# Recommendation tower: one-hot operands read from PSUM, eight tables looked up by products, and a new order at the end

## The edit

The wanted ids, spread by TensorE over the partitions, stay in PSUM and are read there by VectorE and ScalarE, from a bank for each; the copy to SBUF by ScalarE goes. TensorE passes the high part of each table through PSUM in chunks of up to four slices, and VectorE subtracts chunk by chunk from there. Table 12 is gathered now (72 gathers); the table of ten slices that stays is the fourth. ScalarE makes two one-hots of a table of eight slices and three of ten, instead of one. Five tables have a buffer instead of four, and the loads of W1's rows are split differently. At the end, tile 3's transpositions and products come ahead of layer 2 of tile 2, whose accumulators lie in other banks.

```diff
-    picks = [2, 9, 11, 14, 17, 19, 23, 12, 18]
+    picks = [2, 9, 11, 18, 14, 17, 19, 23]
...
-    ON_ACT = [1] * NPK
+    ON_ACT = [3 if n == 10 else 2 for n in RS]
+    CH = 4
+    CHUNKS = [[(r, min(r + CH, n)) for r in range(0, n, CH)] for n in RS]
...
-        ident_r = sb("ident_r", [F, F], F32R)
+        ident_r = sb("ident_r", [P, P], F32R)
...
-        TB = 4
-        WB = 3
-        wanted = sb("wanted", [KP, WB, B])
+        TB = 5
...
-        l2_acc = [mlp[:, e, 2 * P:3 * P] for e in range(2)]
-        l3_acc = mlp[0:1, 0, 3 * P:4 * P]
+        wanted_dve, wanted_act = gram[0:KP, 0, :], gram[0:KP, 1, :]
+        passed = [gram[0:KP, 2 + n, :].rearrange("p (r d) -> p r d", d=D) for n in range(2)]
+        l2_acc = [[tp[:, e, 0:P] if t == NT - 2 else mlp[:, e, 2 * P:3 * P] for e in range(2)] for t in range(NT)]
+        l3_acc = [tp[0:1, 0, P:2 * P] if t == NT - 2 else mlp[0:1, 0, 3 * P:4 * P] for t in range(NT)]
...
+        def chunks(u):
+            return sum(len(c) for c in CHUNKS[:u])
...
-            load_table(2)
-            load_table(3)
+            for u in range(2, TB):
+                load_table(u)
...
-            n, step = 0, len(parts) // (NPK - TB) 
+            n = 0
             for u in range(TB, NPK):
+                step = 12 if u == TB else 6
                 load_wz(n, n + step)
...
VectorE, for each table u
-                dve.wait_ge(wanted_ready, u + 1)
+                dve.wait_ge(ids_spread_dve, u + 1)
                 if u >= 2:
                     dve.wait_ge(selected, u - 1)
                 for r in range(RS[u] - ON_ACT[u]):
-                    nc.vector.tensor_scalar(onehot[:, u % 2, r, :], wanted[:, u % WB, :], row_no[RS[u]][0:KP, r:r + 1],
+                    nc.vector.tensor_scalar(onehot[:, u % 2, r, :], wanted_dve, row_no[RS[u]][0:KP, r:r + 1],
                                             None, ALU.is_equal).then_inc(onehot_dve, 1)
-                dve.wait_ge(hi_ready, u + 1)
-                nc.vector.tensor_tensor(tab_lo[:, u % 2, 0:RS[u]], table[:, u % TB, 0:RS[u]],
-                                        tab_hi[:, u % 2, 0:RS[u]].bitcast(F32), ALU.subtract).then_inc(lo_ready, 1)
+                for n, (r, r1) in enumerate(CHUNKS[u]):
+                    dve.wait_ge(hi_passed, chunks(u) + n + 1)
+                    nc.vector.tensor_tensor(tab_lo[:, u % 2, r:r1], table[:, u % TB, r:r1],
+                                            passed[(chunks(u) + n) % 2][:, 0:r1 - r], ALU.subtract).then_inc(lo_ready, 1)
...
ScalarE
-            def spread(u):
...
-                nc.scalar.copy(wanted[:, u % WB, :], gram[0:KP, u % 4, :]).then_inc(wanted_ready, 1)
...
-                    nc.scalar.activation(onehot[:, u % 2, r, :], wanted[:, u % WB, :], ACT.Abs,
+                    nc.scalar.activation(onehot[:, u % 2, r, :], wanted_act, ACT.Abs,
...
TensorE
             def layer1(t):
-                if t:
-                    pe.wait_ge(y_copied, t)
-                    pe.wait_ge(h2_ready[1], t)
+                seen = min(t, NT - 2)
+                if seen:
+                    pe.wait_ge(y_copied, seen)
+                    pe.wait_ge(h2_ready[1], seen)
...
             def spread(u):
-                if u >= 4:
-                    pe.wait_ge(wanted_ready, u - 3)
-                nc.tensor.matmul(gram[:, u % 4, :], ident_r[:, picks[u] - 1:picks[u]].to_broadcast([F, P]), idsT[:],
-                                 start=True, stop=True).then_inc(ids_spread, 1)
+                one = ident_r[0:F, picks[u] - 1:picks[u]].to_broadcast([F, KP])
+                if u:
+                    pe.wait_ge(onehot_dve, made(u, False))
+                nc.tensor.matmul(wanted_dve, one, idsT[:], start=True, stop=True).then_inc(ids_spread_dve, 1)
+                if u:
+                    pe.wait_ge(apart_ready, made(u, True))
+                nc.tensor.matmul(wanted_act, one, idsT[:], start=True, stop=True).then_inc(ids_spread_act, 1)
+            def pass_high(u, n):
+                r, r1 = CHUNKS[u][n]
+                done = chunks(u) + n
+                if done >= 2:
+                    pe.wait_ge(lo_ready, done - 1)
+                nc.tensor.matmul(passed[done % 2][:, 0:r1 - r], ident_r[0:KP, 0:KP], tab_hi[:, u % 2, r:r1],
+                                 start=True, stop=True).then_inc(hi_passed, 1)
+            spread(0)
             for u in range(NPK):
...
                 pe.wait_ge(hi_ready, u + 1)
+                for n in range(2):
+                    pass_high(u, n)
                 for r in range(RS[u]):
...
                     nc.tensor.matmul(mlp[:, u % 2, :], tab_hi[:, u % 2, r, :], onehot[:, u % 2, r, :],
                                      start=(r == 0), stop=False)
-                pe.wait_ge(lo_ready, u + 1)
+                if u + 1 < NPK:
+                    spread(u + 1)
+                for n in range(2, len(CHUNKS[u])):
+                    pass_high(u, n)
                 for r in range(RS[u]):
+                    if r % CH == 0:
+                        pe.wait_ge(lo_ready, chunks(u) + r // CH + 1)
...
the end, on TensorE (VectorE and ScalarE follow the same order)
             layer1(2)
-            transposes(3, [2, 3])
+            transposes(3, [2, 3, 4, 5])
+            products(3)
             layer2(2)
-            transposes(3, [4])
+            layer1(3)
             layer3(2)
-            transposes(3, [5])
-            products(3)
-            layer1(3)
             layer2(3)
             layer3(3)
```

More of the change, by code:

```diff
@@ L145, in dlrm_tower_kernel @@
         lo_ready = sem("lo_ready")
-        ids_spread = sem("ids_spread")
-        wanted_ready = sem("wanted_ready")
+        ids_spread_dve = sem("ids_spread_dve")
+        ids_spread_act = sem("ids_spread_act")
+        hi_passed = sem("hi_passed")
         apart_ready = sem("apart_ready")
@@ L233, in load_table @@
                 if u >= TB:
-                    sp.wait_ge(lo_ready, u - TB + 1)
+                    sp.wait_ge(lo_ready, chunks(u - TB + 1))
                 src = tables[picks[u] - 1].rearrange("(p r) d -> p r d", r=RS[u])
@@ L341, in layer2 @@
                 eng.wait_ge(l2_full[e], t + 1)
-                relu(h2[:, e, :], l2_acc[e], cols[:, N1T + e:N1T + e + 1]).then_inc(h2_ready[e], 1)
+                relu(h2[:, e, :], l2_acc[t][e], cols[:, N1T + e:N1T + e + 1]).then_inc(h2_ready[e], 1)
             return transposes, products, layer1, layer2
@@ L359, in _ @@
                     dve.wait_ge(ident_ready, 1)
-                    nc.vector.tensor_copy(ident_r[:], ident[0:F, 0:F]).then_inc(idsT_ready, 1)
+                    nc.vector.tensor_copy(ident_r[:], ident[:]).then_inc(idsT_ready, 1)
                 last = nc.vector.tensor_copy(Wz[:, g, :], zeros[:])
@@ L387, in layer3 @@
                 nc.vector.tensor_copy(y[:, :, t].rearrange("o (m j) -> o j m", j=GS),
-                                      l3_acc.rearrange("o (j m) -> o j m", j=GS)).then_inc(y_copied, 1)
+                                      l3_acc[t].rearrange("o (j m) -> o j m", j=GS)).then_inc(y_copied, 1)
             products(0)
@@ L445, in one_hot @@
                     act.wait_ge(selected, u - 1)
-                act.wait_ge(wanted_ready, u + 1)
+                act.wait_ge(ids_spread_act, u + 1)
                 rs = range(RS[u] - ON_ACT[u], RS[u])
                 for r in rs:
-                    nc.scalar.activation(onehot[:, u % 2, r, :], wanted[:, u % WB, :], ACT.Abs,
+                    nc.scalar.activation(onehot[:, u % 2, r, :], wanted_act, ACT.Abs,
                                          bias=row_neg[RS[u]][0:KP, r:r + 1]).then_inc(apart_ready, 1)
@@ L460, in place @@
                                mlp[:, u % 2, :].rearrange("d (t b) -> d t b", b=P)).then_inc(placed, 1)
-            spread(0)
-            spread(1)
             high_part(0)
@@ L468, in _ @@
                     high_part(u + 1)
-                if u + 2 < NPK:
-                    spread(u + 2)
                 if u >= 1:
@@ L490, in _ @@
             layer1(2)
-            transposes(3, [2, 3])
+            transposes(3, [2, 3, 4, 5])
+            products(3)
             layer2(2)
-            transposes(3, [4, 5])
-            products(3)
             layer1(3)
@@ L548, in layer2 @@
                             pe.wait_ge(h1_ready[n // 2], t + 1)
-                        last = nc.tensor.matmul(l2_acc[e], W2s[:, n, e * P:(e + 1) * P], h1[:, n, :],
+                        last = nc.tensor.matmul(l2_acc[t][e], W2s[:, n, e * P:(e + 1) * P], h1[:, n, :],
                                                 start=(n == 0), stop=(n == N1T - 1))
@@ L555, in layer3 @@
                     pe.wait_ge(h2_ready[e], t + 1)
-                    last = nc.tensor.matmul(l3_acc, cols[:, N1T + N2T + e:N1T + N2T + e + 1],
+                    last = nc.tensor.matmul(l3_acc[t], cols[:, N1T + N2T + e:N1T + N2T + e + 1],
                                             h2[:, e, :], start=(e == 0), stop=(e == N2T - 1))
@@ L567, in spread @@
```

(11 more changed lines are left out.)

## The computation

```python
e = jnp.stack([tbl_0[ids[:, 0]], ..., tbl_25[ids[:, 25]]], axis=1)      # (512, 26, 128)
sd = jnp.einsum('bfd,bd->bf', e, dense)
ss = jnp.einsum('bfd,bgd->bfg', e, e)
z = jnp.concatenate([dense, sd, ss[:, iu, ju]], axis=1)                  # pairs with f < g
h = jnp.concatenate([z, dense], axis=1)
h = jnp.maximum(h @ W_top1 + b_top1, 0.0)      # 607 -> 512
h = jnp.maximum(h @ W_top2 + b_top2, 0.0)      # 512 -> 256
y = h @ W_top3                                 # 256 -> 1
```

## Baseline

| | us |
|---|---|
| time, median of three runs (128.23 to 130.05) | 129.44 |
| time of the profiled execution | 127.26 |
| its span | 125.5 |
| PE busy | 102.6 |
| DVE busy | 75.2 |
| ACT busy | 65.0 |
| POOL busy | 77.1 |
| last product of the table stage (L591) ends | 53.5 |
| last subtraction for a low part (L374) ends | 49.2 |
| last gather (L288) is issued | 98.4 |
| products of tile 3 (L521) begin | 106.1 |

### Profiler output for the unedited kernel

How to read it: one execution, slowest core, us unless ns; L and a number is a source line. 1 busy time by engine, 2 the same in 40 slices (tenths; PEclk the granted TensorE clock), 3 DMA queues, 4 the chain that set the end, 5 groups by cost and what they waited for, 6 DMA issues and landing times.

```text
span 125.5 us, 2596 instructions
## 1 busy us (share of the span) xinstructions
PE 102.6 (82%) x990; PEld 85.3 (68%) x990; DVE 75.2 (60%) x198; ACT 65.0 (52%) x146; POOL 77.1 (61%) x78
## 2 busy tenths in 40 slices
PE   0779999999798599969036999979998997943993
PEld 0447768768585478759033999959995995933980
DVE  6399899699989798002964049750894133085111
ACT  7288479874657899032943048540872042084021
POOL 4889888778887789777778787878787500000000
PEclk9999999999999999999975699999999999999599
DMA  3999999796972221121212122212121200000000
GB/s 98 265 244 236 269 216 216 191 245 147 231 195 83 81 60 42 42 60 50 55 50 63 47 64 46 63 42 67 43 68 44 61 1 0 5 0 0 5 0 1
DMA packets 5105, 11.59 MB, mean 92 GB/s; under 512 B 1770, under 2 KB 2290, under 8 KB 5044
## 3 DMA queue, kind: packets, MB, share of 16 engines
q1 hardware_dynamic: 2916, 6.96, 21.9%
q0 software_dynamic: 2176, 4.46, 14.4%
HBM read 11.41 MB, written 0.00 MB: 91 GB/s over the span
## 4 chain that ended last, share of the span: by engine, by line
PE 49%; SPq 17%; DMA 13%; DVE 10%; issue 6%; ACT 4%; ACTq 0%
PE gram L521 13%; DMA table<-in_tbl_dram 13%; PE mlp L538 13%; SPq L243 10%; PE mlp L549 6%; PE tp L510 5%; SPq L237 4%; PE mlp L587 4%; DVE Wdb L321 4%; PE mlp L591 4%; DVE Z L321 4%; PE mlp L532 3%; ACT vecsT L305 2%; DVE vecsT L305 1%; PE mlp L556 1%
## 5 line engine op out<-in xcount | busy, mean ns | idle before, releaser
L288 POOL DMA_INDIRECT vecs<-in_tbl_dram,ids_all x68 | 76.1, 1119 | 21.6 <-issue 20.4
L371 DVE TENSOR_SCALAR onehot<-wanted,row_no 125x512 fp32r<-125x512 f32 x67 | 27.5, 477 | 1.6 <-ACT wanted L435 1.6
L587 PE MATMUL mlp<-onehot,tab_hi 125*128 125x512 f32 x76 | 21.5, 429 | 2.8 <-ACT vecsT L459 1.9
L587 PEld LDWEIGHTS mlp<-onehot,tab_hi 125*128 125x128 f32 x76 | 14.7, 202 | 7.8 <-ACT vecsT L459 2.6
L591 PE MATMUL mlp<-onehot,tab_lo 125*128 125x512 f32 x76 | 19.7, 404 | 0.0
L521 PE MATMUL gram<-vecsT 128*64 128x54 f32 x512 | 16.9, 231 | 3.1 <-ACT vecsT L305 2.0
L521 PEld LDWEIGHTS gram<-vecsT 128*64 128x64 f32 x512 | 16.5, 146 | 4.1 <-issue 2.4
L591 PEld LDWEIGHTS mlp<-onehot,tab_lo 125*128 125x128 f32 x76 | 15.1, 199 | 3.4
L321 DVE COPY Z<-gram 32x128 f32<-32x128 f32 (+3 forms) x32 | 9.0, 283 | 13.8 <-PE gram L521 13.3
L510 PE MATMUL tp<-ident,vecs 128*128 128x128 f32 x68 | 11.6, 300 | 6.4 <-DVE vecsT L309 5.2
L321 DVE COPY Wdb<-gram 32x128 f32<-32x128 f32 (+3 forms) x32 | 9.0, 283 | 10.9 <-PE gram L521 10.4
(11 more groups left out here) (41 smaller groups left out, 87.7 us busy)
## 6 DMA issues: line engine op xcount, KB each, us to landing
table<-in_tbl_dram SPq DMA_DIRECT2D x7, 448.0 KB
table<-in_tbl_dram SPq DMA_DIRECT2D x2, 560.0 KB
vecs<-in_tbl_dram,ids_all POOLq DMA_INDIRECT x68, 3.1
W2s<-in_W_top_dram SPq DMA_DIRECT2D x1, 512.0 KB, 16.2
Wz<-in_W_top_dram SPq DMA_DIRECT2D x25, 16.0 KB
table<-in_tbl_dram SPq DMA_DIRECT2D x7, 52.0 KB
dense_sb<-in_r_dense_features_dram SPq DMA_DIRECT2D x1, 256.0 KB, 5.0
Wda<-in_W_top_dram SPq DMA_DIRECT2D x1, 256.0 KB, 8.4
```

Source lines behind the costliest of these rows:

```text
L288: nc.gpsimd.indirect_dma_start(vecs[:, t % SLOTS, AT[v], :], None, tables[v - 1], bass.IndirectOffsetOnAxis(ids_all[:, t, v - 1:v], 0)).th ...
L371: nc.vector.tensor_scalar(onehot[:, u % 2, r, :], wanted[:, u % WB, :], row_no[RS[u]][0:KP, r:r + 1], None, ALU.is_equal).then_inc(onehot_ ...
L587: nc.tensor.matmul(mlp[:, u % 2, :], tab_hi[:, u % 2, r, :], onehot[:, u % 2, r, :], start=(r == 0), stop=False)
```

## Timing with the edit

Run time went down by 1.4%.

| | before | changed |
|---|---|---|
| time, median of 21 runs each, us | 129.93 (126.82 to 134.46) | 128.01 (125.69 to 130.56) |
| ratio, 95% interval | | 0.986 (0.981 to 0.990) |
| time of the profiled execution, us | 127.26 | 128.68 |
| its span, us | 125.5 | 126.9 |
| mean granted TensorE clock in it | 0.959 | 0.946 |

By the ratio the change makes the kernel 1.4% faster, by the medians 1.5%. The changed kernel's executions fall into two groups, 125.7 to 126.1 us at a mean granted clock of 0.97 and 127.7 to 130.6 at 0.946; the profiled one is of the second, and the ratio compares the first with the shorter executions of the kernel before, so a difference between the two profiles also holds the low clock of the second group.

What follows compares the result with a forecast made beforehand. VectorE and TensorE were taken to bound the table stage, then TensorE and the copies between its stages. +2.0 + 0.5 - 1.8 - 1.7 = -1.0 us, leaned slightly further to 127.8 us; range 123.5 to 131.5 us.

Steps and rivals of the forecast that it cites:

- The price of the reads from PSUM: Table stage: 0.67 us per 512-value operation, 5.4 us per table instead of 4.1; stage ends near 55.5 instead of 53.5, +2 us.
- The gathers: GpSimd's list: four more gathers at 1.25 us lengthen it by 5 us, but table-stage calls get faster; no net cost.
- This comes back: Table stage: the gathers' stretch, 1.23 us busy against 0.95 later, is recovered if VectorE's SBUF reads caused it.
- costing nothing: Last gather lands about when tile 3 wants it, so the longer gather list adds 0 us.
- The order: At the end, layer 2 of tile 2 (1.95 us) leaves the path to tile 3's products; about 1.8 us won.
- The clock: Last 32 products, behind the wait for Z: 3.74 us instead of 5.47, another 1.7 us won.
- mostly filled: Layer 2 of tile 2 was to fill most of TensorE's 3.77 us idle ahead of the last 32 products.
- The longer fifth group: Over the later tiles, the longer fifth group costs about 0.5 us.
- The other side that I named: Shared PSUM bank makes VectorE and TensorE wait at each table, 0.6 us times eight, about 132.5 us; slower had chance 0.17.

## Afterwards

### Why the prediction came out as it did

The prediction said 127.8 us, 1.3% below the 129.44 it started from; measured were 128.01 us and a ratio of 0.986 (0.981 to 0.990). The number held in part by luck: the sum behind it missed in two of its terms, which offset each other.

**The cause of the gain.** In the kernel before, VectorE's table work from SBUF stretched GpSimd's gathers, and TensorE waited for them; the reads from PSUM ended that, and with the gathers early the new order at the end shortens the path. In all seven profiled executions with the reads from PSUM the last of 72 gathers was issued at 91.6 to 92.1 us; with reads from SBUF the last of 68 came at 98.4, 101.9 and 104.8 us, and the last of 72 at 105.9. Neither part was seen to gain by itself: the new order alone came out at 0.999 of the kernel before (0.987 to 1.011), and the change without the new order took 131.29 us where the kernel before took 127.99.

With TensorE's two long waits filled by products of no use, so that its clock stayed up in both kernels, the kernel before took 126.87 us and the changed one 123.01 (124.84 and 122.77 at the shortest), and the former waited 4.6 us for gathers in its profiled execution, the latter not at all. Row by row that pair differs by 2.9 us: the new order at the end gives 1.76, the late gathers 1.65 behind the table stage, and against that stand 0.33 for the table stage, in which the old kernel too waited for gathers (3.1 of the 4.6 us), and 0.2 at the end.

Without the filling only 1.9 us of it is seen (medians of 21 runs, 129.93 and 128.01). The filling gave the changed kernel 128.01 - 123.01 = 5.0 us (medians of different chips) and the kernel before 129.65 - 126.87 = 2.8 us (one chip), although the granted clock of the latter by itself, 0.91 to 0.96, was not above the changed kernel's 0.95 to 0.97. A likely reason, argued and not shown, is that a faster TensorE only waits longer for the old kernel's gathers: 4.6 us in the filled execution, 0.7 in the one without filling. How the 1.4% of the kernels as they are divides between gathers, order and clock is not shown either; their two profiled executions differ the other way (125.5 and 126.9 us of span).

**The price of the reads from PSUM: held.** I put 0.67 us on an operation of 512 values; six one-hots took 4.04 us, two half subtractions 1.27. The table stage was to end 2 us later, near 55.5 us; it ended at 55.3, 1.8 later. That is one pair: over all profiled executions tile 0's products, which follow the stage, began at 54.7 to 55.8 us with the old stage and at 55.7 to 58.5 with the new one. With eight tables read from SBUF it ended 8 us earlier, and that kernel took 131.82 us against 128.32 for the change on the same chip, since TensorE waited 10.5 us for gathers.

**The gathers: right mechanism, wrong size, and left out of the sum.** "This comes back", the prediction said, and the last gather would land about when it is wanted. The last of 72 was issued at 91.6 us, 6.8 us earlier than the last of 68 before, and the last transpositions of tile 3 ran only at 106.0. The step that failed is "costing nothing", a term put at nothing where the gathers were a gain: it read the old kernel's one profiled execution, where TensorE waited 0.7 us for gathers. That execution took 127.26 us, near the short end of 126.8 to 134.5; with the old table stage and the new order, a profiled execution (131.41 us, the longest of four) issued its last gather at 104.8 us and waited 5.7. The Trainium skill's page "SBUF — State Buffer" (Who interferes with whom) says that VectorE operations which take both of its read ports, or have two SBUF inputs, can hold up GpSimd (in the second case where GpSimd reads SBUF), and that one with at most one SBUF input outside those modes does not. The rows agree, and show that both kinds of operation did it: in the kernel before a gather beside one-hots alone took 1.24 us, one beside a subtraction alone 1.53, one beside copies from PSUM 0.94; beside the one-hots and subtractions that read PSUM none took more than 0.95. ScalarE's one-hots did not stretch the one gather that ran beside them without VectorE's table work: 0.94 us, in the kernel before with its waits filled.

**The order: held.** Predicted 1.8 us; tile 3's products begin 1.75 us less behind the third group of its transpositions (4.59 to 2.84). It is also what keeps the change from being a loss: 131.29 us without it against 127.99 for the kernel before. Part of that is clock, as without it the last 32 products took 6.60 us behind 3.77 us of idle time, against 5.47 behind 1.98.

**The clock: missed.** The prediction booked 1.7 us for the last 32 products at full speed, since the idle time ahead of them would be "mostly filled". Its own rows spoke against that, as layer 2's 1.95 us fill about half of 3.77. The idle time fell from 3.77 to 1.98 us, and they still took 5.47 us in all three profiled executions of the changed kernel. Filled to 0.20 us they took 3.84. Nor did the sum have the other long wait, 5.2 us ahead of tile 1's transpositions, behind which the granted clock fell to 0.50: tile 1's products took 6.34 us, against 3.94 with the wait filled. They took 5.07 in the kernel before, which has the same wait, but 6.17 with its table stage and the new order, so the 1.3 us between the two profiles cannot be laid to the change. With the other terms as measured in that pair, 1.8 us for the table stage less 1.75 for the order, the sum comes to about zero: the measured gain of 1.9 us has no term in it, and the 1.7 us that did not come stood in its place.

**The smaller terms.** The longer fifth group was to cost 0.5 us; the stretches that hold it, up to tile 1's products and on to tile 3's transpositions, are 0.08 us shorter together. The other side that I named, VectorE and TensorE waiting for each other at each table, came to 2.9 us over five waits of the one-hots, the longest 1.2 us, and lies within the 1.8 us.

What stays open: how the changed kernel's executions of 125.7 to 126.1 us differ from the traced ones. Full speed in the last 32 products (1.7 us) and 5.07 instead of 6.34 us in tile 1's would give 126.9 - 3.0 = 123.9 us of span, near the 123.9 to 124.3 measured; no profile shows such an execution, so this is an estimate.

### What to carry to other kernels

An engine that seems to have slack in one profiled execution may be late in the others: look at the scatter of the times, and ask which engine's pace could make it, before booking its waits at nothing. A slower read can be the better one if it leaves a shared path to the engine that feeds the end. And when a change removes a wait, ask whether TensorE now idles less or merely elsewhere: two waits of 5.2 and 2.0 us cost this kernel about 5 us by medians beyond their own length (128.01 to 123.01), and 2.9 us at the shortest (125.69 to 122.77), in what ran behind them.

### What the runs showed of the hardware that was not expected

TensorE's granted clock fell behind waits as short as 2 us, and not in every execution: with the same 1.98 us of idle time ahead, the same 32 products took 5.47 us in the changed kernel and 3.84 at a granted clock of 1.00 in a kernel with the same end whose table operands came from SBUF. The Trainium skill's page "TensorE: Matmul & The Clock Gate" (What's actually happening) says that a gate passes half the clock's pulses or all of them by how busy the engine has been; the two rates here, 0.50 and 1.00, agree, and are 1.2 and 2.4 GHz.

Filling is paid back in steadiness, too: at a clock of 1.0 nine of ten runs of the filled kernel lay between 122.77 and 123.66 us, while the changed kernel by itself ranged over 4.9 us.

Gathers beside one and the same table stage took up to 2.41 us in one execution and up to 4.66 in another; with VectorE reading one operand of each table operation from PSUM, all but eight of the 504 gathers in seven profiled executions took 0.94 to 0.95 us. Seven of the eight are the first gathers, 1.10 us each, before the table work; the last, 1.30 us, ran beside an addition of two operands in SBUF.
